# Four quaternion attention layers: products summed in PSUM, GpSimd left out, roll as a view, weights' product during the norm

## The diff under test

In the attention stage of each layer: q, k and v are kept side by side with head 15 repeated ahead of head 0 (width W = 272 instead of 256 for each), so the rolled component is the same buffer read 16 columns earlier and ScalarE's six roll copies go. VectorE forms products, TensorE adds them with their signs into PSUM by matmuls with the identity or its negative (`pe_sum`), and VectorE multiplies those sums from PSUM by the v components. The transposes become matmuls with the signed identity that accumulate the four terms (`pe_turn`). GpSimd has no part in the stage. The argument reduction for the cosine is split between ScalarE (`act_turns`) and VectorE (`dve_reduce`) and done in halves. `basis` times the weights (`pe_weights`) is issued ahead of the norm's transposes. The scan of a later block gets its semaphores counted together (not shown). The diff, cut; removed bodies are in the listing above:

```diff
--- before.py
+++ after.py
...
-CONSTS = dict(ident=P, causal=S, head_scale=2, model_scale=2, diff=P, head_of=HG, first_of=E, spectrum=2 * S, basis=2 * D,
-              split9=E + 1, rest9=1, own_half=2 * HD, fold=S, stack=2 * HD, head_of4=4,
+CONSTS = dict(ident=P, causal=S, head_scale=2, model_scale=2, diff=P, first_of=E, spectrum=2 * S, basis=2 * D,
+              split9=E + 1, rest9=1, fold=S, negative=P, head_of4=4,
               head_of4_top=4, head_of4_end=4, sel_rows=32, sel_sums=32,
...
+            W = HD + D
+            W3 = 3 * (HD + D)
+            SUMS = 14
+            Q, K, V = range(3)
             def __init__(self):
                 (self.pw_psum, self.pw_ready, self.qkv_psum, self.qkv_ready, self.diff_psum, self.diff_ready,
-                 self.rolled, self.reduced, self.cos_ready, self.p3_ready, self.c_ready, self.cT_psum, self.cT_ready,
-                 self.z_psum, self.z_ready, self.y_ps) = (
+                 self.turns, self.reduced, self.cos_ready, self.product, self.summed, self.c_ready, self.cT_psum,
+                 self.cT_act, self.cT_dve, self.z_psum, self.z_ready, self.y_ps) = (
                     sem(f"quat_{n}") for n in ("pw_psum", "pw_ready", "qkv_psum", "qkv_ready", "diff_psum",
...
+                                               "diff_ready", "turns", "reduced", "cos_ready", "product", "summed",
+                                               "c_ready", "cT_psum", "cT_by_act", "cT_by_dve", "z_psum", "z_ready",
+                                               "y_psum"))
+                TD, W3 = T * D, self.W3
+                ends = []
+                (self.aw, self.pw, self.ab, self.pw2, self.x0_, self.x1_, self.x3_, self.arg, self.first, *more) = \
+                    carve((K2, W3), (K2, D), (W3,), (K2, D), (T, W3), (T, W3), (T, W3), (T, W3), (T, self.W),
+                          *[(T, D)] * 9, (K2, N), (K2, N), ends=ends)
+                self.buffers, self.c, self.cT, self.zT = more[0:5], more[5:9], more[9], more[10]
+                self.hidden = scratch[:, 4096:4096 + 8 * N].rearrange("p (a b) -> p a b", a=8)
+            def component(self, part, i, h=None):
+                tiles = slice(0, T) if h is None else slice(2 * h, 2 * h + 2)
+                a = part * self.W + (0 if i == 2 else HD)
+                return (self.x0_, self.x1_, self.x0_, self.x3_)[i][:, tiles, a:a + D]
             def sp(self, sp, s0):
                 sp.wait_ge(stage_done, s0)
...
                     sp.wait_ge(stage_done, 4 * l + (s0 - 2))
                     sp.dma_start(self.aw, A["attn_w"][l, :, :].rearrange("(k p) n -> p k n", p=P)).then_inc(lw_loaded, 16)
                     sp.dma_start(self.pw, A["aproj_w"][l, :, :].rearrange("(k p) n -> p k n", p=P)).then_inc(lw_loaded, 16)
-                    sp.dma_start(self.ab, A["attn_b"][ds(l, 1), :].to_broadcast([P, 3 * D])).then_inc(lw_loaded, 16)
+                    sp.dma_start(self.ab, A["attn_b"][l:l + 1, :].to_broadcast([P, self.W3])).then_inc(lw_loaded, 16)
                     sp.wait_ge(y_psum, 4 * l + 4)
                     fc = A["fc_w"][l, :, :].rearrange("(k p) n -> p k n", p=P)
                     ffn_load(sp, 0, (w1[0][:, 0, :], fc[:, 0, :]), (w1[0][:, 1, :], fc[:, 1, :]),
                              (w2[0][:, :, :], A["mproj_w"][l, :, :].rearrange("(k p) n -> p k n", p=P)))
-            def pe(self, pe, s, l):
+            def pe_weights(self, pe, s, l):
                 pe.wait_ge(stage_done, s)
                 pe.wait_ge(lw_loaded, 48 * l + 48)
                 basis = const("basis").rearrange("p (k n) -> p k n", k=K2)
                 for m in range(K2):
                     for k in range(K2):
-                        ins = pe.matmul(ps[:, 6, m * D:(m + 1) * D], basis[:, k, m * P:(m + 1) * P], self.pw[:, k, :],
+                        ins = pe.matmul(ps[:, 7, m * D:(m + 1) * D], basis[:, k, m * P:(m + 1) * P], self.pw[:, k, :],
                                         start=(k == 0), stop=(k == K2 - 1))
                 ins.then_inc(self.pw_psum, 1)
+            def halves(self, w):
+                return (0, CHUNK), (1, w - CHUNK)
+            def pe_project(self, pe, l, t):
+                if t >= 2:
+                    pe.wait_ge(self.qkv_ready, 4 * l + t - 1)
+                for i, w in self.halves(self.W3):
+                    for k in range(K2):
+                        ins = pe.matmul(bank(2 * (t % 2) + i, w), hT[:, k, t * P:(t + 1) * P],
+                                        self.aw[:, k, i * CHUNK:i * CHUNK + w], start=(k == 0), stop=(k == K2 - 1))
+                ins.then_inc(self.qkv_psum, 1)
+            def pe_diff(self, pe, l, t):
+                pe.wait_ge(self.qkv_ready, 4 * l + t + 1)
+                if t == 1:
+                    pe.wait_ge(self.pw_ready, l + 1)
+                if t >= 2:
+                    pe.wait_ge(self.diff_ready, 4 * l + t - 1)
+                for i, w in self.halves(self.W3):
+                    ins = pe.matmul(bank(4 + 2 * (t % 2) + i, w), const("diff"),
+                                    self.x0_[:, t, i * CHUNK:i * CHUNK + w], start=True, stop=True)
+                ins.then_inc(self.diff_psum, 1)
+            def pe_sum(self, pe, l, product, into, source, sign, first=False, last=False, each=False):
+                pe.wait_ge(self.product, 12 * l + product)
+                for h in range(2):
+                    ins = pe.matmul(bank(2 * into + h).rearrange("p (t d) -> p t d", t=2),
+                                    const("ident" if sign > 0 else "negative"), source[:, 2 * h:2 * h + 2, :],
+                                    start=first, stop=last)
+                    if each or h:
+                        ins.then_inc(self.summed, 1)
+            def pe_turn(self, pe, l, i, tiles):
+                pe.wait_ge(self.c_ready, 5 * l + i + (1 if tiles[0] == 0 else 2))
+                for t in tiles:
+                    for k in range(K2):
+                        ins = pe.matmul(ps[:, k, t * P:(t + 1) * P], self.c[i][:, t, k * P:(k + 1) * P],
+                                        const("negative" if i else "ident"), start=False,
+                                        stop=(i == 3 and t == T - 1))
+                return ins
+            def pe(self, pe, s, l):
+                basis = const("basis").rearrange("p (k n) -> p k n", k=K2)
+                pe.wait_ge(stage_done, s)
+                self.pe_project(pe, l, 0)
+                self.pe_project(pe, l, 1)
+                self.pe_diff(pe, l, 0)
+                self.pe_project(pe, l, 2)
+                self.pe_diff(pe, l, 1)
+                self.pe_project(pe, l, 3)
+                self.pe_diff(pe, l, 2)
+                self.pe_diff(pe, l, 3)
+                b = self.buffers
+                pe.wait_ge(self.qkv_ready, 4 * l + 4)
+                self.pe_sum(pe, l, 1, 0, self.first[:, :, HD:], 1, first=True)
+                self.pe_sum(pe, l, 1, 0, self.first[:, :, 0:D], -1)
+                pe.wait_ge(self.diff_ready, 4 * l + 4)
+                self.pe_sum(pe, l, 2, 2, b[0], 1, first=True)
+                self.pe_sum(pe, l, 3, 1, b[2], 1, first=True)
+                self.pe_sum(pe, l, 4, 0, b[3], -1)
+                self.pe_sum(pe, l, 5, 3, b[4], 1, first=True)
+                self.pe_sum(pe, l, 6, 0, b[1], -1, last=True)
+                self.pe_sum(pe, l, 7, 1, self.first[:, :, 0:D], 1)
+                self.pe_sum(pe, l, 8, 1, b[0], -1, last=True)
+                self.pe_sum(pe, l, 9, 2, b[2], -1)
+                self.pe_sum(pe, l, 10, 2, b[3], 1, last=True)
+                pe.wait_ge(self.c_ready, 5 * l + 1)
+                for k in range(K2):
+                    pe.matmul(bank(k), zero_row, consts[0:1, 0:CHUNK], start=True, stop=False)
+                self.pe_turn(pe, l, 0, range(T))
+                self.pe_sum(pe, l, 11, 3, b[4], 1)
+                self.pe_turn(pe, l, 1, range(T))
+                self.pe_sum(pe, l, 12, 3, b[1], 1, last=True, each=True)
+                self.pe_turn(pe, l, 2, range(T))
+                self.pe_turn(pe, l, 3, range(0, 2))
+                self.pe_turn(pe, l, 3, range(2, 4)).then_inc(self.cT_psum, 1)
+                pbias = rows[0:1, l * D + row_at["aproj_b"][0]:(l + 1) * D + row_at["aproj_b"][0]]
                 for t in range(T):
...
+                    pe.matmul(bank(4 + t, D), one_row, pbias, start=True, stop=False)
+                pe.wait_ge(self.cT_act, l + 1)
+                pe.wait_ge(self.cT_dve, l + 1)
                 for m in range(K2):
                     for k in range(K2):
                         ins = pe.matmul(bank(2 + m), basis[:, k, m * P:(m + 1) * P], self.cT[:, k, :], start=(k == 0),
                                         stop=(k == K2 - 1))
...
+                    ins.then_inc(self.z_psum, 1)
+                for k in range(K2):
+                    pe.wait_ge(self.z_ready, 2 * l + k + 1)
+                    for t in range(T):
```

(174 more changed lines are left out.)

97 lines of the change are left out of this document (21 added, 76 removed), and 3 rows, old and new, of the table TERMS.

## The computation

```python
L, E, H = (4, 256, 16)
def _to_quaternion(x):
    p1 = jnp.diff(x, axis=1, prepend=x[:, :1])
    p2 = jnp.roll(x, 1, axis=2)
    p3 = jnp.cos(x)
    return jnp.stack([x, p1, p2, p3], axis=-1)

def _hamilton(a, b):
    ...
    return jnp.stack([a0 * b0 - a1 * b1 - a2 * b2 - a3 * b3, a0 * b1 + a1 * b0 + a2 * b3 - a3 * b2,
                      a0 * b2 - a1 * b3 + a2 * b0 + a3 * b1, a0 * b3 + a1 * b2 - a2 * b1 + a3 * b0], axis=-1)

def _attention(x, aw, ab, pw, pb):
    qkv = (x @ aw + ab).reshape(B, S, H, 3 * HD)
    q, k, v = jnp.split(qkv, 3, axis=-1)
    qk = _hamilton(_to_quaternion(q), _to_quaternion(k))
    qkv_p = _hamilton(qk, _to_quaternion(v))
    f = jnp.fft.fftn(qkv_p.astype(jnp.complex64), axes=(-3, -2))
    out = jnp.fft.ifftn(f * _spectral_filter(S), axes=(-3, -2)).real
    a = out[..., 0] * (1.0 + 0.1 * _modulation(S))
    return a.reshape(B, S, E) @ pw + pb

for i in range(L):
    x = x + attention(layernorm(x))
    x = x + mlp(layernorm(x))
```

## Where the time went without the edit

| what | value |
|---|---|
| kernel before, median of 3 | 2970.95 us |
| profiled execution, its time | 2967.55 us |
| its span in the profile | 2965.8 us |
| TensorE matmuls busy | 2398.5 us (81%) |
| VectorE busy | 1718.4 us (58%) |
| ScalarE busy | 1145.4 us (39%) |
| GpSimd busy | 433.7 us (15%), 307 instructions |
| mean granted TensorE clock | 0.897 of full speed |

### One profiled run, no edit

How to read it: one execution, slowest core, us unless ns; L and a number is a source line. 1 busy time by engine, 2 the same in 40 slices (tenths; PEclk the granted TensorE clock), 3 DMA queues, 4 the chain that set the end, 5 groups by cost and what they waited for, 6 DMA issues and landing times.

```text
span 2965.8 us, 47283 instructions
## 1 busy us (share of the span) xinstructions
PE 2398.5 (81%) x19406; PEld 1869.6 (63%) x19406; DVE 1718.4 (58%) x3287; ACT 1145.4 (39%) x1947; POOL 433.7 (15%) x307
## 2 busy tenths in 40 slices
PE   6999999626364647886979999987998889999768
PEld 4788887414142425655867777765797777777535
DVE  6656652464545453645766767754665667666432
ACT  3333332202020212233326666653333566666331
POOL 1211220132222220011022111101002111111000
PEclk9999999868585857988999999997899999999779
DMA  3000100200000001103210100001231000100042
GB/s 115 23 23 23 45 1 29 76 20 29 20 29 20 29 0 43 54 22 100 86 45 24 46 24 24 24 2 58 86 100 40 29 24 24 46 24 2 20 158 93
DMA packets 74637, 124.40 MB, mean 42 GB/s; under 512 B 5652, under 2 KB 56118, under 8 KB 74423
## 3 DMA queue, kind: packets, MB, share of 16 engines
q1 hardware_dynamic: 74424, 121.37, 12.0%
HBM read 120.83 MB, written 0.52 MB: 41 GB/s over the span
## 4 chain that ended last, share of the span: by engine, by line
PE 56%; issue 17%; DVE 16%; ACT 6%; DVEq 2%; POOL 1%; DMA 0%; POOLq 0%; SPq 0%; ACTq 0%
PE ps L870 8%; PE ps L1367 7%; PE ps L1344 4%; PE ps L888 4%; ACT w L1072 4%; PE ps L813 3%; DVE scratch L1799 3%; PE ps L855 3%; DVE scratch L1802 2%; PE ps L243 2%; PE ps L839 2%; PE ps L856 2%; PE ps L251 2%; PE ps L366 2%; PE ps L1722 1%
## 5 line engine op out<-in xcount | busy, mean ns | idle before, releaser
L870 PE MATMUL ps<-consts,w 128*128 128x128 f32 (+1 forms) x1664 | 273.4, 278 | 78.3 <-DVE w L1143 40.0
L1135 DVE TENSOR_REDUCE scratch<-ps 128x1 f32<-128x512 f32 (+1 forms) x512 | 262.4, 568 | 46.4 <-PE ps L856 40.8
L870 PEld LDWEIGHTS ps<-consts,w 128*128 128x128 f32 (+1 forms) x1664 | 196.2, 141 | 134.0 <-issue 66.9
L1072 ACT ACTIVATE w<-ps 128x512 f32<-128x512 f32 x256 | 153.1, 598 | 315.9 <-PE ps L870 315.9
L1143 DVE COPY w<-ps 128x512 f32<-128x512 f32 (+1 forms) x256 | 125.1, 489 | 235.0 <-PE ps L870 234.3
L1077 ACT ACTIVATE w<-ps,scratch 128x512 f32<-128x512 f32 (+1 forms) x384 | 255.8, 706 | 12.0 <-DVE scratch L1137 8.9
L366 PE MATMUL ps<-rounded 128*128 128x512 f32 x984 | 235.9, 398 | 17.0 <-DVEq L482 12.8
L366 PEld LDWEIGHTS ps<-rounded 128*128 128x128 f32 x984 | 186.1, 192 | 60.3 <-DVEq L482 12.9
L1367 PE MATMUL ps<-scratch 128*128 128x256 f32 (+2 forms) x896 | 205.4, 383 | 0.0
L855 PE MATMUL ps<-rounded,hT_rounded 128*128 128x512 f32 (+1 forms) x512 | 202.1, 395 | 3.0 <-POOL rounded L999 2.4
L813 PE MATMUL ps<-rounded 128*128 128x512 f32 (+1 forms) x768 | 188.0, 383 | 10.9 <-DVE rounded L1114 10.9
(11 more groups left out here) (364 smaller groups left out, 4449.7 us busy)
## 6 DMA issues: line engine op xcount, KB each, us to landing
scratch<-in_ctxT SPq DMA_DIRECT2D x32, 801.0 KB, 5.3
w<-in_w_l SPq DMA_DIRECT2D x16, 1024.0 KB, 7.7
scratch<-in_ctx SPq DMA_DIRECT2D x24, 512.0 KB, 5.1
w<-in_w_l SPq DMA_DIRECT2D x16, 512.0 KB, 4.4
w<-in_w_l SPq DMA_DIRECT2D x27, 256.0 KB, 3.0
scratch<-in_w_l SPq DMA_DIRECT2D x6, 1024.0 KB, 13.1
w<-in_fc_w SPq DMA_DIRECT2D x8, 512.0 KB, 4.4
w<-in_mproj_w SPq DMA_DIRECT2D x4, 1024.0 KB, 7.0
```

The lines of the kernel that those rows point to most:

```text
L870: ins = pe.transpose(ps[0:n, 4, i * P:(i + 1) * P], self.p[J % 2][:, kt * P:kt * P + n], ident)
L1072: act.activation(o, i, ACT.Copy).then_inc(self.pT_act, 1)
L1135: dve.tensor_reduce(part[:, c:c + 1], bank(c, self.WIDTHS[c]), AX.X, ALU.max)
```

## A guess before measuring

The attention stage was taken as a serial chain bound by VectorE in its middle; saving 35 us in layers two to four and about 24 in the first, together 130 us, gave 2840 us, range 2812 to 2870.

## On the chip

The edit saved 4.5% of the run time.

The changed kernel took 2834.21 us (median of 4 runs, 2829.45 to 2836.55), the kernel before 2972.11 us over its 4 runs by then. The ratio is 0.9548, with a 95% interval from 0.9509 to 0.9586. The prediction was 2840 us.

The account below looks back on a forecast made before the run.

Parts of the forecast that it names:

- 1.23 us each without GpSimd: Attention stage: VectorE's 1024-element operations, 3.20 us beside GpSimd, each cost 1.23 us once GpSimd is left out.
- The step on the sums: Attention after the cosines: VectorE needs 14 us for products and values, TensorE about 22, so TensorE ends at 53.
- TensorE's work behind the cosines: Attention stage: nine remaining sums, four turns of 1.96 us and the zeroing take TensorE about 22 us.
- part of the early sums: TensorE's signed sums: an early part may meet the lower granted clock, though all work at half clock was held unlikely.
- about 9 at full clock: Attention tail: copy, basis, spectrum and output product add about 9 us, reaching 62 us.
- Half clock: TensorE's new work all at half clock: layer about 115 us, kernel about 3005; held unlikely, 0.02 for slower.
- The first layer: Layer one's attention: weights' product, waiting for its DMA, delays the norm's transposes by 7.6 us; about 24 us saving stays.
- The roll copies: Attention stage: ScalarE's roll copies were hidden behind the serial chain, so removing them gives nothing.

## Afterwards

### Why the prediction was right, and where a term was off

The time lies within 6 us of the 2840 us predicted, and the gain, 138 us measured against 131, has the size that was forecast. In the profiled executions 131.3 us went: 124.3 in the four attention stages, where the forecast had 130, 3.6 in the feed-forwards behind them, 2.2 ahead of the block and 1.2 behind it. The forecast had put those last 7 us at nothing, so that the total came so close is in part luck.

- **The main cause is that the serial stretch of quaternion work in each layer got shorter and the tail behind it was nearly halved; GpSimd's clash was only a part.** In the second layer, from the end of the last projection to the end of the transposes, 65.1 us passed before and 42.2 pass now; from there to the next norm's transposes it was 24.5 us and is 12.8. What lies ahead grew by 1.0 us, and the stage as a whole went from 106.2 to 72.7 us. With only GpSimd's work moved to VectorE, the kernel took 2924.0 us, 45 less than the 2969.2 of the kernel before beside it, and VectorE's stretch, from the start of the argument reduction to the transposes, shrank from 61.9 to 54.2 us, 7.7 us a layer. With everything of the change but the signed sums, it took 2860.15 us; the whole change 2834.2. So of the 138 us, taken in this order, GpSimd's removal brings 45 (31 of them the stretch itself), the view, the overlap, the weights' product in the norm and the shorter tail together 64, and the sums on TensorE 26; the rest is the drift of the kernel before between the sets of runs.
- **The middle 64 us** were read from traces and not tried one by one. In the second layer, between the kernel that only leaves GpSimd out and the one with everything but the signed sums, 14.2 us went from the end of the last projection to the last transposes (55.4 to 41.2), and 6.7 us of tail behind them (26.5 to 19.9, at a granted clock of 0.56 before and 0.70 with the sums on VectorE), while the projections grew by 1.0 us more than the moved weights' product gave. Of the 14.2 us, 5.0 are the argument reduction (three VectorE instructions took 8.5 us, and two now take 3.5 while ScalarE does the rounding), 3.9 are three subtractions that the accumulating transposes took over, 2.8 are products formed while projections still ran, and 1.2 are one product fewer, since the product over the width of 272 holds both the plain and the rolled one. That makes 12.9 of 14.2.
- **The step "1.23 us each without GpSimd" held**: 1.2 us throughout. The Trainium skill (GPSIMD Engine Reference, section 1, Specifications) says that the two engines share their SBUF interfaces and contend when a VectorE instruction has two SBUF inputs. The trace agrees, with 3.20 us beside GpSimd and 1.23 us alone for the same two-input operation.
- **The step on the sums named the right bound.** It said that the seven last products would take VectorE 14 us but TensorE's sums, turns and zeroing about 22, so that TensorE sets the end. It did: in the last 26.2 us ahead of the tail TensorE was busy without a gap and VectorE for 13.0 us. Given back to VectorE, the sums lengthened the path up to the last turned product by 1.5 to 3.7 us a layer (59.4 against 57.9 us in the second), 10.9 us in all, and the tails by 11.1 us.
- **The term that was mis-sized is TensorE's work behind the cosines**: "about 22 us, so TensorE ends at 53". It took 26.2 us and ended at 57.9, in the second layer. Part of the miss is in the adding up: nine sums of 1.72 us and four turns of 1.96 us are 23.3 us by the prediction's own prices, before the zeroing, which took 1.91 us. In the kernel only eight sums stand there. VectorE reached the cosine products at 31.7 instead of 30. The work itself needs 23.3 us at the full clock (measured with TensorE kept busy ahead of it by idle matmuls). The other 2.9 us are the clock: TensorE waits 2.9 us for VectorE's fifth product, after a wait of 1.5, and the six sums behind it then took 13.5 us; with idle matmuls in those waits they took 10.57 in all four layers. The prediction had expected the low clock, if at all, only for "part of the early sums"; it fell on the later ones. Reserves made up for it: 72.7 us were measured where 71 were forecast.
- **The tail, "about 9 at full clock"**, took 9.5 us up to the last addition in the second layer, at a granted 1.00. Half clock had been the forecast's way to a slower kernel, and it was a cost of the kernel before: with TensorE kept busy ahead of the tail, that kernel's tail went from 26.5 to 19.7 us and its time to 2953.7 us. The Trainium skill (TensorE: Matmul & The Clock Gate, "What's actually happening") has throttled as the default state and activity as what releases it. The traces agree, with 0.56 granted in the tail behind a stretch in which TensorE was busy for 5.5 of 61.9 us, and 1.00 behind one in which it was busy for 37.8 of 42.2. With the sums on VectorE it was busy for 19.3 of 43.8 us, and 0.70 was granted in the tail.
- **The first layer** was forecast to keep 24 us, because the weights' product waits for a DMA ahead of the norm's transposes; it kept 22.1. With the product put back behind the norm that layer was 3.9 us shorter, 1.7 of them by faster sums, and the whole kernel only 5.4 us slower (1.9 us in the profiled executions). Moving the product is worth less than its own 3.7 us a layer: in the second layer the projections' first instructions took 7.44 us behind the gap and 5.48 us directly behind the product, so that either the product or the projections meet the slow clock.
- **The roll copies** were said to have been hidden. Put back into the changed kernel, 3.7 us of copying a layer, they made VectorE wait 0.50 us in the second layer, whose stage still took 72.7 us, and the kernel took 2836.09 us, 1.9 more and within the spread. So in the changed kernel they are hidden; in the kernel before this was not tried.

What stays open: the sum of small shifts in the clock from one layer to another. The six sums took between 10.57 and 13.51 us in the four layers of one execution of the changed kernel. Which layer pays is not explained by any run here. The regrouped semaphores of the later block were not tried alone; the profiles leave 1.2 us for all that lies behind the four layers.

### What to carry to other kernels

Moving elementwise sums from VectorE to a matmul with the identity does not make them cheaper in itself: here 1024 float32 columns cost TensorE 1.72 us and VectorE 1.23 us, and of the 22 us that it saved in the profiled executions about half came from TensorE's higher clock in what came behind. Before giving GpSimd a share of two-input work beside VectorE, compare the stretch with VectorE alone: here eleven operations more on VectorE ended 7.7 us earlier. And when an early product is moved ahead of a wait on the same queue, check what stands behind it in the first iteration, where its data may still be in flight.

### What the runs showed of the hardware that was not expected

- GpSimd and VectorE did not slow each other evenly. In the kernel before, a VectorE operation on 3072 elements kept the 3.36 us that it also takes without GpSimd, although GpSimd's first product had been started beside it, and it was GpSimd's first two products that together took 8.78 us, where later ones took 3.14 each. The next pairs ran at 3.20 and 3.14 us:

```profile
582.06 3.36 DVE L1825 TENSOR_TENSOR scratch<-scratch 128x3072 f32<-128x3072 f32 x1
582.14 8.78 POOL L1799 TENSOR_TENSOR scratch<-scratch 128x1024 f32<-128x1024 f32 x2 [150.15 <-ACT scratch L1767]
```

- A wait of TensorE of 2.9 us behind one of 1.5 us was followed by the lower clock in the second and third layer, for a part of the sums in the first, and not in the fourth, where the first wait was even longer, 1.85 us. The granted clock changes what a wait costs beyond its own length: 2.9 us of waiting were followed by 2.9 us of slower sums.
- Filling waits with idle matmuls had an exact local effect (10.57 us for the six sums in all four layers), but only 4 us in the whole kernel, within the spread, where 6 to 8 were expected.
